# Preparing the second pair's delta during the first pair's scans, a fourth place for spectrum tiles, and an earlier load of x

**Profiler page.** One profiled execution on the slowest core, in us unless ns is written; L12 is line 12 of the kernel. 1 busy time (PEld: TensorE's weight loads), 2 busy tenths in 40 slices (PEclk: granted clock), 3 DMA queues, 4 the chain that ended last, 5 costly groups with the idle time before them and its releaser, 6 DMA issues.

```text
span 5328.6 us, 89402 instructions
## 1 busy us (share of the span) xinstructions
PE 4165.5 (78%) x31512; PEld 2006.9 (38%) x31512; DVE 3437.9 (65%) x3394; ACT 2309.1 (43%) x3107; POOL 1602.6 (30%) x1542
## 2 busy tenths in 40 slices
PE   4786887777777868778688499999999996866667
PEld 1311123111232111331112366666666665533353
DVE  3598975799865989559897344455445441578642
ACT  1455632655425555245563244444444440244420
POOL 0096940587702969108694000000000000000000
PEclk8898998898988989899899799999999995788778
DMA  5000010000010000100001622222222228000008
GB/s 136 0 1 0 1 33 32 1 1 1 17 48 1 1 1 1 64 0 1 0 1 32 247 86 84 80 87 87 80 80 84 80 75 202 17 1 1 0 1 316
DMA packets 163599, 263.99 MB, mean 50 GB/s; under 512 B 16609, under 2 KB 117089, under 8 KB 158497
## 3 DMA queue, kind: packets, MB, share of 16 engines
q1 hardware_dynamic: 163360, 260.93, 14.9%
HBM read 163.90 MB, written 96.99 MB: 49 GB/s over the span
## 4 chain that ended last, share of the span: by engine, by line
PE 56%; DVE 17%; issue 11%; ACT 7%; DMA 5%; SPq 1%; DVEq 1%; POOL 1%; ACTq 0%; POOLq 0%
PE PS L1366 9%; PE PS L1525 8%; PE PS L1497 8%; PE PS L406 4%; PE PS L1373 4%; PE PS L1361 3%; DVE XB L990 3%; DVE G L1048 3%; PE PS L1316 2%; PE PS L1478 2%; PE PS L1344 2%; PE PS L1548 2%; ACT PS L700 2%; DVE HT L916 2%; DVE dBu L966 2%
## 5 line engine op out<-in xcount | busy, mean ns | idle before, releaser
L1245 POOL TENSOR_TENSOR hc<-XB,CS 128x512 f32<-128x512 f32 x512 | 556.5, 1093 | 1246.3 <-DVE XB L990 1238.4
L700 ACT ACTIVATE PS<-PS,a_neg 128x512 f32<-128x512 f32 x1024 | 634.4, 658 | 634.6 <-PE PS L1366 634.6
L1366 PE MATMUL PS<-DEL,sel 32*128 32x512 f32 x2048 | 615.1, 674 | 345.4 <-ACT dus L707 144.0
L1497 PE MATMUL PS<-VP,M 64*128 64x256 f32 x8192 | 633.7, 295 | 93.6 <-DVE G L1048 38.0
L753 ACT ACTIVATE G<-PS 128x1024 f32<-128x1024 f32 x544 | 563.7, 1062 | 318.1 <-PE PS L1497 311.4
L1048 DVE COPY G<-PS 128x1024 f32<-128x1024 f32 x480 | 574.1, 1223 | 129.9 <-PE PS L1497 127.9
L1366 PE MATMUL PS<-DU,sel 32*128 32x512 f32 x2048 | 621.1, 681 | 22.1 <-DVE DU L945 22.1
L1497 PEld LDWEIGHTS PS<-VP,M 64*128 64x128 f32 x8192 | 529.8, 186 | 224.6 <-issue 69.4
L1373 PE MATMUL PS<-hc,sel 128*32 128x512 f32 x2048 | 549.1, 619 | 23.0 <-POOL hc L1245 23.0
L1245 POOL TENSOR_TENSOR hc<-HT,CS 128x512 f32<-128x512 f32 x512 | 551.8, 1093 | 8.7 <-DVE HT L990 4.2
L1366 PEld LDWEIGHTS PS<-DEL,sel 32*128 32x128 f32 x2048 | 166.3, 192 | 808.3 <-issue 584.9
(11 more groups left out here) (261 smaller groups left out, 6144.9 us busy)
## 6 DMA issues: line engine op xcount, KB each, us to landing
p_scratch<-PT SPq DMA_DIRECT2D x64, 512.0 KB, 2.9
PL<-p_scratch SPq DMA_DIRECT2D x32, 1024.0 KB, 5.0
XB<-in_x_dram SPq DMA_DIRECT2D x8, 2048.0 KB, 7.7
uf_scratch<-SU SPq DMA_DIRECT2D x4, 4096.0 KB, 17.9
UW<-uf_scratch SPq DMA_DIRECT2D x128, 128.0 KB, 2.7
yf_scratch<-YS SPq DMA_DIRECT2D x64, 256.0 KB, 2.2
YL<-yf_scratch SPq DMA_DIRECT2D x8, 2048.0 KB, 23.0
UF<-in_weight_dram SPq DMA_DIRECT2D x14, 1024.0 KB, 14.2
```

Of the source, the lines that this page charges most:

```text
L700: act.activation(dA[s % 4], dA[s % 4], ACT.Exp, scale=a_neg[:, s:s + 1]).then_inc(da_ready, 1)
L1245: pool.tensor_tensor(hc[:, s % HD, :], hs[s], CS[:, par, seq(s), :], ALU.mult)\
L1366: pe.matmul(bank, spread_of[rows, s // 4, :], src[rows, c * TC:(c + 1) * TC], start=True, stop=True).then_inc(done, 1)
L1497: mm = pe.matmul(PS[:, 2 * (t % RING) + r, h * 2 * SLOTS:(h + 1) * 2 * SLOTS], M2[rows, 2 * t + h, :], VP[rows, part, :], start=(part == 0 ...
```

**Starting point.**

| what | value |
|---|---|
| median of 3 runs (lowest to highest) | 5320.34 us (5312.17 to 5322.31) |
| the profiled execution: its time, its span | 5330.48 us, 5328.6 us |
| busy in the span: PE, DVE, ACT, POOL | 78%, 65%, 43%, 30% |
| mean granted TensorE clock, of full speed | 0.909 |
| from 3032 to 4346 us (STU chunks): PE, DVE, ACT busy, of 1314.0 us | 1223.2, 647.7, 630.2 us |
| scans (L990), all four forms | 280.3 + 275.1 + 274.6 + 274.2 us busy, idle before them 3.4 + 5.2 + 0.1 + 0.0 us |
| matmuls into the spectrum tiles (L1497) | 633.7 us busy, idle before them 93.6 us |

**Task.**

```
# first half, per batch: layer norm, 3x3 depthwise conv + norm + gelu, norm, then for 4 groups of 32 channels:
u = silu(conv1d(x @ Win)); z = silu(x @ Wz)          # 64 inner channels, 4096 tokens
dt, B, C = split(u @ Wx)
delta = softplus(dt @ Wdt + b)
h[t] = exp(delta[t] * A) * h[t-1] + delta[t] * B[t] * u[t]      # 16 states per channel
y = (sum over states of h * C + D * u) * z;  out = y @ Wout     # then norm, proj, + x

# second half, on tokens (4 x 4096 x 128), "STU":
U = causal convolution of x with 16 filters by FFT of length 8192;  out = sum over filters of U @ M[k]
```

**Modification.** ScalarE and TensorE make the second pair's relu, abs and exp of delta in pieces of 512 tokens within the first pair's chunks (in chunks 1 to 7 for the piece before, and the last piece after them). Between the pairs only the logarithm, the addition and the product with u are left, with products interleaved with additions; TensorE starts pair 1 once the first quarter of `DU` is there, and the last `yv` of pair 0 is made behind the products. B and C of pair 1's first chunk are made in pair 0's last. ScalarE's loop over chunks is written out.

The STU tiles take four places of two PSUM banks in place of three; the inverse transform takes one of the places at its turn. The next chunk's filters and spectra change order, and the waits on the copies at a chunk's start are split by place.

The next batch's `x` is loaded into `XIN[0]` (the u of pair 0), behind the second load of the current one, and the batch's first norm reads it there.

```diff
+SLOT_ORDER = (0, 2, 1, 3)
+Y_POS = 26
...
-        Y_AT = 22
+        def place(t):
+            return t + (t >= Y_POS)
+        def bank(t):
+            return 2 * SLOT_ORDER[place(t) % 4]
+        Y_BANK = 2 * SLOT_ORDER[Y_POS % 4]
         def pool_products(n):
...
-                sp.wait_ge(x1_stored, 16 * b + 16)
-                sp.dma_start(XB[:, :], a["x"][bass.ds(b, 1), :, :].rearrange("o c n -> (o c) n")).then_inc(x_in, 16)
+            sp.dma_start(XIN[0][:, :], a["x"][0]).then_inc(x_in, 16)
+            def batch_sp(b, last=False):
                 sp.wait_ge(gated, b * (NPAIR * NTC) + (NPAIR * NTC + 1))
                 sp.dma_start(XB[:, :], a["x"][bass.ds(b, 1), :, :].rearrange("o c n -> (o c) n")).then_inc(x_in, 16)
+                if not last:
+                    sp.wait_ge(x_in, 32 * b + 32)
+                    sp.dma_start(XIN[0][:, :], a["x"][bass.ds(b + 1, 1), :, :].rearrange("o c n -> (o c) n")).then_inc(x_in, 16)
                 sp.wait_ge(utok_ready, NQ * b + NQ)
                 sp.dma_start(u_dram[bass.ds(b, 1), :, :].rearrange("o (n p) c -> p (o n) c", p=P),
                              DEL[:, :].rearrange("p (n c) -> p n c", c=C)).then_inc(u_stored, 16)
-                sp.wait_ge(ar_added, NTC * b + NTC)
+                sp.wait_ge(ar_added, NTC * b + 2 * NTC)
                 sp.dma_start(x1_dram[bass.ds(b, 1), :, :].rearrange("o c n -> (o c) n"), XB[:, :])\
                     .then_inc(x1_stored, 16)
+            with sp.Fori(0, B - 1) as b:
...
+                    n_dt = b * (NQ + NTC)
+                    if p == 0:
+                        for q in range(NQ):
+                            act.wait_ge(dt_ready, n + (q + 1))
+                            act.activation(ch(DU, q), pq(q), ACT.Abs, bias=v("dt_b")).then_inc(dt_abs, 1)
+                        for q in range(NQ):
+                            act.wait_ge(dt_abs, n_dt + (q + 1))
+                            act.activation(ch(DU, q), ch(DU, q), ACT.Exp, scale=-1.0).then_inc(dt_exp, 1)
                     for q in range(NQ):
-                        act.wait_ge(dt_ready, k + (q + 1))
-                        act.activation(ch(DU, q), pq(q), ACT.Abs, bias=v("dt_b")).then_inc(dt_abs, 1)
-                    for q in range(NQ):
-                        act.wait_ge(dt_abs, k + (q + 1))
-                        act.activation(ch(DU, q), ch(DU, q), ACT.Exp, scale=-1.0).then_inc(dt_exp, 1)
-                    for q in range(NQ):
-                        act.wait_ge(dt_exp, k + (q + 1))
+                        act.wait_ge(dt_exp, n_dt + ((q + 1) if p == 0 else NQ + 2 * (q + 1)))
                         act.activation(ch(DU, q), ch(DU, q), ACT.Ln, bias=1.0).then_inc(dt_log, 1)
+                    def dt_act(c, bank):
+                        act.wait_ge(dt1_ps, b * NTC + (c + 1))
+                        act.activation(ch(DEL, c, TC), PS[:, bank, :], ACT.Relu, bias=v("dt_b"))
+                        act.activation(ch(DU, c, TC), PS[:, bank, :], ACT.Abs, bias=v("dt_b")).then_inc(dt_abs, 1)
+                    def dt_exp_act(c):
+                        act.wait_ge(dt_abs, n_dt + NQ + (c + 1))
...
-                            if k >= 4 and not last:
+                            if k == 3 and p == 0 and not first:
+                                dt_act(c_now - 1, 6 - par)
+                            if k == 4 and p == 0 and not first:
+                                dt_exp_act(c_now - 1)
+                            if k >= 4 and (p == 0 or not last):
                                 bc_act(tk + 1, 1 - par, k - 4, 6 - par)
+                        if last and p == 0:
+                            dt_act(c_now, 4)
+                            dt_exp_act(c_now)
                     t0 = b * (NPAIR * NTC) + p * NTC
-                    chunk_act(t0, 0, first=True)
-                    with act.Fori(0, (NTC - 2) // 2) as two:
-                        i = two * 2
-                        for par in (1, 0):
-                            c = 1 if par else 2
-                            chunk_act(t0 + c + i, par)
-                    chunk_act(t0 + (NTC - 1), 1, last=True)
+                    for c in range(NTC):
+                        chunk_act(t0 + c, c, c % 2, first=(c == 0), last=(c == NTC - 1))
                 norm_act(act, norm, l0_norms(b, 3), DEL, DU, v("eps"))
...
-                    for q in range(NQ):
-                        dve.wait_ge(dt_abs, k + (q + 1))
-                        dve.tensor_scalar(ch(DEL, q), pq(q), v("dt_b"), 0.0, ALU.add, ALU.max).then_inc(dt_relu, 1)
+                    t0 = b * (NPAIR * NTC) + p * NTC
+                    if p == 0:
+                        for q in range(NQ):
+                            dve.wait_ge(dt_abs, b * (NQ + NTC) + (q + 1))
+                            dve.tensor_scalar(ch(DEL, q), pq(q), v("dt_b"), 0.0, ALU.add, ALU.max).then_inc(dt_relu, 1)
                     for q in range(NQ):
                         dve.wait_ge(dt_log, k + (q + 1))
-                        dve.wait_ge(dt_relu, k + (q + 1))
+                        if p == 0:
+                            dve.wait_ge(dt_relu, n + (q + 1))
                         dve.tensor_tensor(ch(DEL, q), ch(DEL, q), ch(DU, q), ALU.add).then_inc(delta_ready, 1)
-                    for q in range(NQ):
-                        dve.wait_ge(delta_ready, k + (q + 1))
-                        dve.tensor_tensor(ch(DU, q), ch(DEL, q), ch(XIN[p], q), ALU.mult).then_inc(du_ready, 1)
+                        if q:
...
-                norm_pe(pe, norm, l0_norms(b, 0), lambda q: ch(XB, q), DU, lambda q: pe.wait_ge(x_in, 32 * b + 16))
+                def x_loaded_for_norm(q):
+                    if q == 0:
+                        pe.wait_ge(x_in, 32 * b + 16)
+                    pe.wait_ge(ar_added, b * NTC + (2 * q + 2))
+                norm_pe(pe, norm, l0_norms(b, 0), lambda q: ch(XIN[0], q), DU, x_loaded_for_norm)
...
+                        project(w_dt[:, :], XIN[0], lambda q: None, dt_ready)
                     t0 = b * (NPAIR * NTC) + p * NTC
                     def spread_bc(c, i, bank):
                         rows = slice(64 * (i % 2), 64 * (i % 2) + 64)
...
+                        pe.matmul(PS[:, bank, :], w_dt[:, :], ch(XIN[1], c, TC), start=True, stop=True).then_inc(dt1_ps, 1)
                     def spread(src, c, s, bank, done):
...
                                 add(tk, par, k - 3)
                             elif not first:
                                 add(tk - 1, 1 - par, NS // 2 + k - 3)
-                            if k >= 4 and not last:
...
                                     pe.wait_ge(bc_copied, tk * 4 + k)
-                                elif not first:
+                                elif p == 0 and not first:
+                                    pe.wait_ge(dt_abs, b * (NQ + NTC) + NQ + c)
+                                elif p:
                                     pe.wait_ge(yv_ready, tk)
                                 spread_bc(c + 1, k - 4, 6 - par)
+                        if last and p == 0:
+                            dt_pe(c, 4)
                         if last:
                             for k in range(NS // 2 - 3, NS // 2):
                                 add(tk, par, k)
...
+                        mm = pe.matmul(PS[:, Y_BANK + wl, :], D3[:, wl, r, :], pairs[:, r, :], start=(r == 0), stop=(r == 1))
                     mm.then_inc(y_ps, 1)
             def chunk_pe(i, first=False, last=False):
+                def evicted(t):
+                    if by_act[t]:
+                        pe.wait_ge(g_act, tiles(True, NT32) * i + tiles(True, t + 1))
+                    else:
+                        pe.wait_ge(g_dve, tiles(False, NT32) * i + tiles(False, t + 1))
                 pe.wait_ge(v_lo, i + 1)
                 for t in range(NT32):
-                    if t >= RING:
-                        e = t - RING
-                        if by_act[e]:
-                            pe.wait_ge(g_act, tiles(True, NT32) * i + tiles(True, e + 1))
-                        else:
-                            pe.wait_ge(g_dve, tiles(False, NT32) * i + tiles(False, e + 1))
-                    elif not first:
-                        pe.wait_ge(p_act, 2 * i)
-                        pe.wait_ge(p_dve, 2 * i)
+                    at = place(t) - 4
+                    if at >= 0 and at != Y_POS:
+                        evicted(at - (at > Y_POS))
+                    elif at == Y_POS and not first:
+                        pe.wait_ge(ys_act, i)
+                        pe.wait_ge(ys_dve, i)
+                    elif t == 3:
+                        pe.wait_ge(us_act, i + 1)
+                        pe.wait_ge(us_dve, i + 1)
+                    elif not first and t in (0, 2):
+                        pe.wait_ge(p_act, 2 * i - (t == 0))
+                        pe.wait_ge(p_dve, 2 * i - (t == 0))
                     for h in range(2):
                         for part in range(2):
```

(127 more changed lines are left out.)

4 lines of the change are left out of this document (1 added, 3 removed).

**Outcome.** Faster: a run takes 4.6% less time than it did.

The changed kernel takes 5075.41 us, the median of four runs (5063.27 to 5086.64), beside 5321.22 us before: a ratio of 0.9541 (95% interval 0.9517 to 0.9566), 246 us less.

A forecast was written before the change was run, and what follows sets the result against it. It took three places with different limits, each on the path that sets the end: pair switch, batch change, STU chunks. 5320 - 68 - 54 - 68 + 20 = 5150 us, range 5100 to 5215 us, 0.96 to faster.

The forecast's parts named there:

- What a fourth place for the spectrum tiles is worth: STU chunks: a fourth place and the split wait remove about 2.2 us a chunk, 68 us in 31 chunks.
- The wait at the start: STU chunk's start: TensorE waits 27.8 us in 28 chunks for the chunk before's last copy; split wait removes most.
- The price in the first pair's chunks: First pair's chunks: an extra matmul waiting for yv can delay the next spreading; 0.6 us in 32 chunks, 20 us added.
- the forecast's way to a slower kernel: First-pair chunks: relu, abs, exp delay spreading and exponentials, 6.6 us in 32 chunks, 211 us, about 5341 us; slower 0.02.
- Between the pairs: Pair 0's last scan to pair 1's first: idle stretch from 32 to about 15 us, 17 us in four batches, 68 us.
- the terms named for the 15 us: Left between pairs: table load 1.28 us, one logarithm, VectorE's additions and products about 9 us, one yv.
- From batch to batch: Batch's end: with x in another tile the norm's matmuls follow directly; about 18 us go three times, 54 us.
- the price not paid: First pair's chunks: 0.6 us in each of 32 chunks, 20 us added to the time.
- the switch: From pair 0 to pair 1: 17 us less in each of four batches, 68 us.
- the change of batch: Between batches: about 18 us less, three times, 54 us.

**Why the prediction was right in its direction and too small.**

The forecast was 5150 us, from 5100 to 5215; the kernel takes 5075. The main cause of the measured outcome is the STU stage: with that part alone the kernel before took 5208.12 us beside 5315.25, 107 us less, and the trace of the whole change has 110.7 us there, the largest share of its 267.2 us.

- **What a fourth place for the spectrum tiles is worth: the step that failed.** The prediction took it from TensorE's recorded waits in 28 chunks, 33.5 us for VectorE's copies and 27.8 us for the last copy of the chunk before, 1.2 and 1.0 us a chunk, 68 us in all. A chunk became 3.5 us shorter. The wait at the start was sized rightly: with it put back alone a chunk took 0.98 us more, the kernel 5105.3 us in one execution. The fourth place was not: from the first tile's start to the last one's a chunk took 24.8 us before and 22.0 after, 2.8 us less where 1.2 were assumed (0.4 us came back behind the tiles). With the depth put back to three in the changed kernel a chunk took 3.5 us more (39.3 to 42.8) and the kernel 5188.69 us in place of 5075.41; that is more than 2.8 us because in the changed kernel the inverse transform takes a place of the ring too. Two things were missed. ScalarE's copies ended waits as well, 18.9 us in the same 28 chunks or 0.7 us a chunk, which the sum left out. And the recorded idle time is not the whole cost of a stop: in the trace before, tiles started 0.683 us apart, and only 0.563 apart after, so that 0.12 us x 22 tiles = 2.6 us a chunk could be had, while the matmuls' busy time, 633.7 us for work that is shown as 575.9 after the change, hid part of it. A burst of one tile is shown as 0.74 us, one of twenty as 11.34, or 0.567 each. The Trainium skill, "Perfetto Trace Analysis", section "Tensor Engine Instruction (MATMUL, LD_WEIGHTS)", says that the ends of matmuls are estimated by the profiler, not observed. The trace agrees: 57.8 us of busy time went away together with the waits, and it is the starts that give the right size.

- **The price in the first pair's chunks.** 0.6 us a chunk, 20 us in all, were added for TensorE's extra matmul and ScalarE's relu, abs and exp. Measured: none (834.0 us of scans before, 832.9 after, 25.9 us a chunk in both). That relu and abs fit into ScalarE's idle time was right, but the step at which they run has more of it than the 1.28 us that were read: ScalarE idles 1.95 us there before a pair of exponentials, beside VectorE's yv (the sum over states plus D times u), which puts off the next scan as well (that yv is the reason is a reading of the timeline, not tested). With the work in it the exponentials start 0.4 us later against the scans than before, and before, the scan behind them had started 0.9 us later than they allowed. So the work was free because it fitted, with about 0.5 us to spare; when it was made twice, a chunk took 2.0 us more. Of the forecast's way to a slower kernel, with two table loads in each of these chunks and 6.6 us a chunk, nothing came: the changed kernel's trace has no table load between the first and the last scan of pair 0.

- **Between the pairs.** The scheme was right, both sides of the difference were too short. The idle stretch was forecast to go from 32 to 15 us; it went from 33.8 to 37.7 us, by the batch, to 17.6 us. The gain is 18.7 us a batch, 74.7 us where 68 were forecast. The way from the products to the first scan was put at 2.4 us before, where it took 6.6 us, and left out after, where 3.1 us lie between VectorE's last product and the scan; the terms named for the 15 us (a table load of 1.28 us, a logarithm, 9 us of additions and products, a yv of 0.75 us) add up to about 12 us only. On that way the granted clock is 0.50 before (2633 to 2646 us) and 0.51 after (2497 to 2509 us), the lower of its levels (1.2 GHz), behind 10.2 and 4.4 us in which TensorE idled, and a spreading matmul takes 1.21 us in place of 0.69.

- **From batch to batch.** 18 us were forecast three times, 54 us; 55 us came, but not all where they were forecast. The wait between the last addition and the first centring fell from about 19 to 2.4 us, 49.3 us in all. The other 5.9 us came from the norm right behind, which the forecast had not counted: its 16 matmuls took 7.03 us in place of 9.05 to 9.49. In the last batch before, behind 16 us of idle TensorE, the granted clock was 0.50 in their first 3.8 us; it is 1.00 now.

- **What belongs to no part.** From the start of the last STU chunk to the end the changed kernel's trace has 16.3 us less. 2.4 of them lie in that last chunk, which the change shortens (its 256 matmuls end after 38.2 us in place of 40.6); the other 13.9 us lie behind it, mainly in layer 1, whose code is the same. In six traces of six kernels the stretch took 966.9, 950.6, 960.7, 961.2, 962.9 and 960.1 us at mean granted clocks of 0.78, 0.80, 0.79, 0.78, 0.79 and 0.79. The profiled execution of the changed kernel was the shortest of its four, which lie 23 us apart, so the 13.9 us should not be booked to the change; how far the clock alone makes them was not tested. By medians 246 us remain, against 170 forecast: of the 76 us, 43 are the STU stage, 21 the price not paid, 7 the switch and 1 the change of batch; 4 stay unassigned. The parts between the pairs and between the batches are read from the traces; neither was run alone.

The Trainium skill, "Perfetto Trace Analysis", section "Matmul Optimizations", asks to use all eight PSUM banks. The runs agree for the tiles of this stage: in six banks they start 0.683 us apart, in eight 0.563. But with eight banks and a depth of three they start 0.679 us apart, so here the depth in flight counts, not the number of banks touched.

**What to carry to other kernels.**

To price a stall of TensorE, don't add up its recorded idle time: measure the distance from start to start of equal groups, and compare it with a stretch where nothing stops (0.683 us a tile beside 0.55 from the first tile of a chunk to the second stood in the trace before the change was made). Where two engines share the copies out of a ring and a copy (1.06 and 1.22 us here) takes about as long as TensorE's two tiles (1.13 us), one more place can be worth more than the waits that stand out. Work put into the idle time of an engine beside the critical one is free up to the slack of its next hand-over; look up that slack in the timeline at the exact step, from what the next instruction really needs (here the first of two exponentials, about 0.5 us to spare, and not the second, 0.15 us). Beyond it the critical engine pays, and a backlog is paid at the steps behind too.

**What the runs showed of the hardware.**

- The recorded busy time of matmuls depends on the waits around them: 575.9 us and 644.2 us for the same 8192 matmuls at a granted clock of 1.00 in that stage, with four tiles in flight and with three.
- After an idle stretch of TensorE the clock came back late: in pair 1's first chunk it was 0.74 from 2512 to 2530 us although TensorE was busy 15.0 of 18 us, after 0.51 in the 12 us before, when it was busy 4.2 us. Halving the idle stretch between the pairs didn't keep the clock up, and pair 1's first chunk took 27.4 us in this batch, as it did before (27.3), the following 25.9 to 26.1.
- Behind the last STU chunk, mainly in layer 1's unchanged code, the way to the end took 912 us in the changed kernel's trace, 926 us in the trace before and 920 to 923 us in the four others; the mean granted clock from that chunk's start on was 0.80, 0.78 and 0.78 to 0.79.
